# Scan stage: a 32-column row table, a first chunk without GpSimd, stored decays, and an earlier B

**Trace summary.** The page is one execution under the profiler, slowest core; times in us unless marked ns, Lnnn a source line. Parts: engine busy times, 40 slices in busy tenths (PEclk is TensorE's granted clock), DMA queues, the critical chain, the costliest instruction groups (busy, mean ns, idle before and its releaser), DMA issues. The chain is left out here.

```text
span 2596.9 us, 35649 instructions
## 1 busy us (share of the span) xinstructions
PE 2291.6 (88%) x11940; PEld 1677.2 (65%) x11940; DVE 1705.1 (66%) x3337; ACT 1175.1 (45%) x2277; POOL 1218.3 (47%) x1047
## 2 busy tenths in 40 slices
PE   5999968999999999999789999897688889877798
PEld 3766757888888888888757776686232333323587
DVE  5344246777777777777554332777588889898776
ACT  4333125555555555555352331431566465644331
POOL 4121236566665656566331122244467666666342
PEclk8999978999999999999979999998699999999999
DMA  3000010000000000000010000100000000000001
GB/s 102 1 1 1 1 58 1 1 13 2 10 4 12 9 1 1 2 1 1 26 45 1 1 1 1 33 19 28 0 1 1 1 0 1 0 1 1 27 25 33
DMA packets 26121, 30.04 MB, mean 12 GB/s; under 512 B 5697, under 2 KB 23361, under 8 KB 25938
## 3 DMA queue, kind: packets, MB, share of 16 engines
q1 hardware_dynamic: 25938, 27.73, 3.4%
HBM read 25.63 MB, written 2.10 MB: 11 GB/s over the span
## 5 line engine op out<-in xcount | busy, mean ns | idle before, releaser
L1971 POOL TENSOR_TENSOR mamba_state_times_C<-mamba_state,mamba_C_on_all 128x512 f32<-128x512 f32 x256 | 330.4, 1312 | 193.0 <-DVE mamba_state L2414 167.9
L1406 POOL TENSOR_SCALAR attn_prob<-attn_prob,attn_inv_row_sum,attn_step_gate 128x256 f32<-128x256 f32 (+7 forms) x256 | 210.7, 824 | 254.7 <-DVE attn_inv_row_sum L1721 252.5
L103 POOL TENSOR_TENSOR gffn_hiddenT_lo<-gffn_gate_up,gffn_hiddenT_hi 128x512 fp32r<-128x512 f32 x88 | 113.4, 1289 | 444.9 <-ACT gffn_hiddenT_hi L688 444.9
L1632 ACT CAST attn_probT_hi<-banks 128x512 fp32r<-128x512 f32 (+3 forms) x384 | 172.2, 484 | 237.0 <-PE banks L1520 236.9
L2045 PE MATMUL banks<-mamba_state_times_C,all_ident 128*128 128x512 f32 x512 | 263.1, 618 | 8.9 <-POOL mamba_state_times_C L1971 7.1
L103 DVE TENSOR_TENSOR attn_probT_lo<-banks,attn_probT_hi 128x512 fp32r<-128x512 f32 (+3 forms) x384 | 200.1, 549 | 61.0 <-ACT attn_probT_hi L1632 59.1
L1714 DVE TENSOR_REDUCE attn_row_max<-banks 128x1 f32<-128x256 f32 (+7 forms) x256 | 192.2, 751 | 65.9 <-PE banks L1511 65.3
L2251 ACT ACTIVATE banks<-mamba_delta,mamba_A 128x512 f32<-128x512 f32 x256 | 176.6, 691 | 81.3 <-DVE mamba_state L2414 79.9
L1624 ACT ACTIVATE attn_prob<-banks,attn_minus_max 128x256 f32<-128x256 f32 (+7 forms) x256 | 192.3, 751 | 39.6 <-DVE attn_minus_max L1716 39.0
L746 DVE TENSOR_TENSOR gffn_gate_up<-gffn_silu_gate,banks 128x512 f32<-128x512 f32 x88 | 60.5, 687 | 217.7 <-PE banks L642 190.7
L107 PE MATMUL banks<-attn_probT_hi,attn_v_hi 128*128 128x256 f32 (+1 forms) x640 | 184.4, 288 | 15.5 <-DVE attn_probT_lo L103 15.5
(11 more groups left out here) (398 smaller groups left out, 6685.8 us busy)
## 6 DMA issues: line engine op xcount, KB each, us to landing
rffn_w<-in_f_w SPq DMA_DIRECT2D x16, 256.0 KB, 2.8
gffn_raw_w<-in_f_gate_proj_w SPq DMA_DIRECT2D x2, 1408.0 KB, 6.4
gffn_raw_w<-in_f_up_proj_w SPq DMA_DIRECT2D x2, 1408.0 KB, 9.3
gffn_raw_w<-in_f_down_proj_w SPq DMA_DIRECT2D x2, 1408.0 KB, 6.4
all_x<-in_x SPq DMA_DIRECT2D x1, 2048.0 KB, 8.3
attn_wq<-in_at_wq SPq DMA_DIRECT2D x4, 512.0 KB, 4.0
attn_wo<-in_at_wo SPq DMA_DIRECT2D x4, 512.0 KB, 3.8
rffn_w<-in_f_w SPq DMA_DIRECT2D x16, 128.0 KB, 2.7
```

What stands on the lines that cost most here:

```text
L103: return eng.tensor_tensor(lo, value, hi.bitcast(F32), ALU.subtract)
L1406: pl.tensor_scalar(pr, pr, rden[:, n:n + 1], step_gate[:, b, i, h:h + 1], ALU.mult, ALU.mult).then_inc(s_sp, 1)
L1971: pl.tensor_tensor(hc[:, g % HCR, :], h[:, g % HR, :], call[:, g // C % 2, :], ALU.mult).then_inc(s_hc, 1)
```

**Starting point.**

| what | value |
|---|---|
| time, median of 3 | 2595.55 us (2595.1 to 2595.61) |
| profiled execution | 2598.6 us, span 2596.9 us |
| TensorE busy in the span | 2291.6 us (88%) |
| VectorE busy | 1705.1 us (66%) |
| ScalarE busy | 1175.1 us (45%) |
| GpSimd busy | 1218.3 us (47%) |
| scans, VectorE (L2414) | 256, first at 1875.3 us, last at 2407.7 us |

**Task.**

```python
xz = einsum('bld,ed->bel', h, in_proj_w)            # h is the normalised x, two sequences
x, z = xz[:, :512], xz[:, 512:]
x = silu(conv1d(x, conv_w, 4 taps, depthwise) + conv_b)
x_dbl = einsum('bdl,kd->blk', x, x_proj_w)          # dt_lo (16), B (16), C (16)
delta = softplus(dt_lo @ dt_proj_w.T + dt_proj_b)
# for each time t, state is (512 channels, 16):
h = h * exp(delta_t * A) + delta_t * B_t * x_t
y_t = sum(h * C_t, axis=-1)
out = einsum('ble,de->bld', (y + x * D) * silu(z), out_proj_w)
```

**Change tried.** The row table has 32 columns in place of 32 by 128, and the broadcasts read a column with stride zero. In the first chunk VectorE does the normalising, the positive part, one plus and the rounding correction; ScalarE builds half of the convolution diagonals early and half in the first chunk's loop. Ahead of the SiLUs ScalarE computes three more decays into a buffer in SBUF. The broadcast of B stands a unit earlier, and the x_dbl products are spread over four units.

```diff
-        pick = pool.sb("row_to_all", [6 * S, 2 * S, P], BF16)
+        pick = pool.sb("row_pick", [6 * S, 2 * S], BF16)
+        spare = pool.sb("decay_ahead", [P, 3, BLK])
...
-                   31: ("out", 0), 32: ("out", 0), 35: ("dbl", 0), 36: ("dbl", 0),
-                   39: ("dt", 0), 41: ("dt", 1), 43: ("dt", 2), 45: ("dt", 3), 47: ("out", 1), 48: ("out", 1),
-                   51: ("z", 0), 54: ("z", 1), 57: ("z", 2), 60: ("z", 3)}
+                   31: ("out", 0), 32: ("out", 0), 35: ("dbl", 0), 36: ("dbl", 1), 37: ("dbl", 2), 38: ("dbl", 3),
+                   41: ("dt", 0), 43: ("dt", 1), 45: ("dt", 2), 47: ("dt", 3), 49: ("out", 1), 50: ("out", 1),
+                   53: ("z", 0), 56: ("z", 1), 59: ("z", 2), 62: ("z", 3)}
...
+        SILU_AT, AHEAD = 31, 3
+
+        def decay_bank(g):
+
+            first = SILU_AT + 2
+            j = g % U
+            return spare[:, j - first, :] if first <= j < first + AHEAD else bankA[g % 2]
+
+        def decayed_before(g):
+
+            if SILU_AT + 2 <= g % U < SILU_AT + 2 + AHEAD:
+                return g - U
+            old = g - 2
+            while SILU_AT + 2 <= old % U < SILU_AT + 2 + AHEAD:
+                old -= 2
+            return old
...
-                pl.memset(pick[:, :, :], 0.0).then_inc(s_pk, 1)
+                pl.memset(pick[:, :], 0.0).then_inc(s_pk, 1)
                 for part in range(3):
                     pl.wait_ge(s_pk, part + 1)
-                    pl.affine_select(out=pick[:, :, :], in_=pick[:, :, :], pattern=[[-1, 2 * S], [0, P]],
+                    pl.affine_select(out=pick[:, :], in_=pick[:, :], pattern=[[-1, 2 * S]],
                                      compare_op=ALU.not_equal, fill=1.0, base=-2 * S * part,
                                      channel_multiplier=1).then_inc(s_pk, 1)
-                pl.wait_ge(s_rstd, 2)
-                for n in range(1, NBLK):
-                    normalise(n)
                 left_of_hi(0)
                 low(0, 0)
-                for c in range(C):
-                    positive_less(0, c)
...
-                    pe.matmul(bankBC[:, :], pick[:, n, :], bc3[:, ch % 2, :], start=True, stop=True).then_inc(s_B, 1)
+                    pe.matmul(bankBC[:, :], pick[:, n:n + 1].broadcast_to([6 * S, P]), bc3[:, ch % 2, :], start=True, stop=True).then_inc(s_B, 1)
...
                 for c, bank in enumerate((bankY[3], psum[0], psum[1], bankY[0])):
                     steps_product(0, c, bank)
+                turn(1)
...
-                        if j % C == 1 and j > 1:
+                        if j % C == 0 and j:
                             b_on_all(step + 1) if step % S < S - 1 or ch < CHS - 1 else None
...
+                act.wait_ge(s_w[W_CONV], 16)
+                for c in range(C // 2):
+                    diagonals(c)
                 act.wait_ge(s_tr, 1)
...
-                act.wait_ge(s_w[W_CONV], 16)
-                for c in range(C):
-                    for tap in range(TAPS):
-                        ins = act.activation(cwd[:, c, tap, :], consts["ident"][:, :], ACT.Copy, scale=cw[:, c, tap:tap + 1])
-                ins.then_inc(s_cd, 1)
...
-                    if g + 1 < CHS * U:
+                    if g + 1 < CHS * U and not SILU_AT < j <= SILU_AT + AHEAD:
                         decay(g + 1)
...
+                    if ch == 0 and j in (16, 18):
+                        diagonals(C // 2 + (j - 16) // 2)
                     what, which = ACT_JOBS.get(j, (None, 0))
                     if what == "silu":
+                        for more in range(AHEAD):
+                            decay(g + 2 + more)
                         silus(ch, k)
...
+                dve.wait_ge(s_rstd, 2)
+                normalise(1)
+                normalise(2)
...
                 for i in range(2):
-                    rounding(0, i)
+                    first_positive(2 * i, first_steps[2 * i])
+                    first_positive(2 * i + 1, first_steps[2 * i + 1])
+                    first_rounding(i)
+                    first_positive_less(i)
+                normalise(3)
```

More of the change, by code:

```diff
@@ L1874, in mamba @@
+                   53: ("z", 0), 56: ("z", 1), 59: ("z", 2), 62: ("z", 3)}
         ACT_JOBS = {2: ("x", 0), 5: ("x", 1), 8: ("x", 2), 11: ("x", 3),
                     15: ("conv", 0), 20: ("conv", 1), 25: ("conv", 2), 30: ("conv", 3), 31: ("silu", 0),
-                    38: ("dbl", 0), 40: ("dt", 0), 41: ("mid", 0), 42: ("dt", 1), 43: ("exp", 0), 44: ("dt", 2),
-                    45: ("plus", 0), 46: ("dt", 3), 47: ("exp", 1), 49: ("plus", 1), 50: ("log", 0), 53: ("z", 0),
-                    54: ("log", 1), 56: ("z", 1), 59: ("z", 2), 62: ("z", 3)}
@@ L1879, in mamba @@
-        POOL_JOBS = {40: ("left", 0), 43: ("low", 0), 49: ("q", 0), 51: ("q", 1), 54: ("q", 2), 56: ("q", 3)}
-        DVE_JOBS = {32: ("history", 0), 34: ("out", 0), 47: ("t", 0), 50: ("out", 1), 51: ("t", 1), 53: ("delta", 0), 54: ("dx", 0),
-                    58: ("delta", 1), 59: ("dx", 1)}
+                    40: ("dbl", 0), 42: ("dt", 0), 43: ("mid", 0), 44: ("dt", 1), 45: ("exp", 0), 46: ("dt", 2),
+                    47: ("plus", 0), 48: ("dt", 3), 49: ("exp", 1), 51: ("plus", 1), 52: ("log", 0), 55: ("z", 0),
@@ new lines, in mamba @@
+                    56: ("log", 1), 58: ("z", 1), 61: ("z", 2), 63: ("z", 3)}
+        POOL_JOBS = {42: ("left", 0), 45: ("low", 0), 51: ("q", 0), 53: ("q", 1), 56: ("q", 2), 58: ("q", 3)}
+        DVE_JOBS = {32: ("history", 0), 34: ("out", 0), 49: ("t", 0), 52: ("out", 1), 53: ("t", 1), 56: ("delta", 0),
+                    57: ("dx", 0), 61: ("delta", 1), 62: ("dx", 1)}
+        SILU_AT, AHEAD = 31, 3
[3 more added lines that the diff above has]
+            return spare[:, j - first, :] if first <= j < first + AHEAD else bankA[g % 2]
@@ L1911, in _ @@
             def _(pl):
[L1912 to L1920, removed]
                 def left_of_hi(k):
@@ L1999, in convolve, with x_dbl @@
                         ins.then_inc(s_cv, 1)
[L2001 to L2004, removed]
+                def x_dbl(k, bank, c):
+                    ins = pe.matmul(bank[0:ROWS, :], wx[:, c, :], xc[:, k % 2, c, :], start=(c == 0), stop=(c == C - 1))
+                    if c == C - 1:
                         ins.then_inc(s_xd, 1)
@@ L2024, in b_on_all @@
                         pe.wait_ge(s_Cs, step)
-                    pe.matmul(bankBC[:, :], pick[:, n, :], bc3[:, ch % 2, :], start=True, stop=True).then_inc(s_B, 1)
+                    pe.matmul(bankBC[:, :], pick[:, n:n + 1].broadcast_to([6 * S, P]), bc3[:, ch % 2, :], start=True, stop=True).then_inc(s_B, 1)
                 def c_on_all(step):
                     pe.wait_ge(s_db, step + 1)
-                    pe.matmul(bankBC[:, :], pick[:, step % S + S, :], bc3[:, step // S % 2, :], start=True,
-                              stop=True).then_inc(s_C, 1)
+                    pe.matmul(bankBC[:, :], pick[:, step % S + S:step % S + S + 1].broadcast_to([6 * S, P]),
+                              bc3[:, step // S % 2, :], start=True, stop=True).then_inc(s_C, 1)
                 def ysum(g):
@@ L2050, in wait_bank @@
                     before = [PE_JOBS[t] for t in sorted(PE_JOBS) if t < j and PE_JOBS[t] != PE_JOBS[j]]
+                    if PE_JOBS[j][0] == "dbl":
+                        if PE_JOBS[j][1]:
+                            return
                     if k == CHS:
@@ L2087, in job @@
                         if not again:
-                            pe.wait_ge(s_cd, 1)
+                            pe.wait_ge(s_cd, which + 1)
                             pe.wait_ge(s_xe, k * C + which + 1)
@@ L2096, in job @@
                     elif what == "dbl":
-                        if not again:
+                        if which == 0:
                             pe.wait_ge(s_xc, k * C + C)
-                        x_dbl(k, bankX, int(again))
+                        x_dbl(k, bankX, which)
                     elif what == "dt":
@@ L2114, in _ @@
                 pe.wait_ge(s_xe, C)
-                for part in range(2):
-                    pe.wait_ge(s_xc, 2 * part + 2)
-                    x_dbl(0, bankY[2], part)
+                for c in range(C):
+                    pe.wait_ge(s_xc, c + 1)
+                    x_dbl(0, bankY[2], c)
                 pe.wait_ge(s_w[W_DT], 16)
@@ L2126, in _ @@
                     project(0, c, bankY[c - 1], DI, s_zp)
-                for n in range(1, NBLK):
+                for n in range(2, NBLK):
                     turn(n)
@@ L2158, in _, with diagonals @@
             def _(act):
+                def diagonals(c):
+                    for tap in range(TAPS):
+                        ins = act.activation(cwd[:, c, tap, :], consts["ident"][:, :], ACT.Copy, scale=cw[:, c, tap:tap + 1])
+                    ins.then_inc(s_cd, 1)
                 def take_x(k, c, bank):
@@ L2188, in silus, with take_dt @@
```

(64 more changed lines are left out.)

**Effect.** New time over old: 0.9819, so faster.

| | before | after |
|---|---|---|
| median | 2595.32 us (4 runs, 2594.83 to 2595.61) | 2548.76 us (4 runs, 2545.56 to 2550.52) |
| ratio to before, 95% interval | | 0.9819 [0.9802, 0.9836] |
| span of the profiled execution | 2596.9 us | 2545.3 us |
| lead-in: the stage's first standard deviation to the first scan | 1803.0 to 1875.3: 72.3 us | 1795.8 to 1842.5: 46.7 us |
| loop: start of the first scan to start of the last | 1875.3 to 2407.7: 532.4 us | 1842.5 to 2354.8: 512.3 us |

The median fell by 46.6 us, which is 1.8%. The lead-in is taken from ScalarE's first standard deviation of the stage, which the normalising needs. The profile's parts give 25.6 us in the lead-in and 20.1 us in the loop. The profiled execution of after also came to the stage 7.2 us sooner, in stages that the change doesn't touch (its whole span is 51.6 us shorter).

The account below looks back on a forecast made before the run. The scan stage was taken as a lead-in plus 256 scans paced by VectorE. Gains of 26 (lead-in), 16 (stored decays) and 17 us (B's wait) sum to 59, so 2595.5 - 59 = 2536 us, range 2524 to 2553.

Parts of the forecast that it names:

- the lead-in: Scan stage up to its first scan, at 1875.29 us before: first scan expected near 1849, 26 us earlier.
- the table change: Scan loop: VectorE waits 5.86 us at ScalarE's table change, once in each of four chunks, 23 us.
- the gain from the earlier B: Scan loop: with B's broadcast a unit earlier and x_dbl products spread, 17 of VectorE's 27.2 us wait goes.
- The row table: Lead-in: GpSimd's 4096-column selects hold up VectorE's normalising, 12.60 us; a 32-column table saves about 11 us.
- The rest of the lead-in: Lead-in: VectorE's waits of 11.47 and 3.51 us addressed by moving work and diagonals, for about 8 us more VectorE work.
- The stride-zero weight read: TensorE's B and C broadcasts: reading one column with stride zero should cost the same as a dense read.
- the strongest way to a slower kernel: Rival: stride-zero loads cost over half a microsecond more for each of 128 broadcasts, ending near 2605 us; slower 0.02.
- The stored decays: Scan loop: three decays stored ahead of the SiLUs leave about 2 us of each table-change wait, 16 us gained.
- The 65 us of idle time: Scan loop: VectorE's idle time there, counted as 15.9 + 22.3 + 27.2 us.

**Why the forecast held as a whole and missed in the loop.**

The kernel was forecast to fall from 2595.5 us to 2536 us, in a range of 2524 to 2553 us. It took 2548.8 us. The direction, the lead-in and the table change held; the gain from the earlier B was the step that failed.

**The main cause of the 46.6 us.** Two things. The lead-in of the scan stage is 25.6 us shorter (72.3 to 46.7 us), of which 12.1 us came with the short row table alone (that kernel took 2584.6 us). The scan loop is 20.1 us shorter (532.4 to 512.3 us), and all of it is the three decays stored ahead of the SiLUs. Added to the short table alone they took the loop from 530.9 to 510.0 us and the time from 2584.6 to 2562.7 us; with them taken out of the whole change the loop went back to 533.8 us and the time to 2574.8 us. The rest of the change made the loop 2 to 3 us longer, with the stored decays (510.0 to 512.3 us) or without them (530.9 to 533.8 us).

**Some luck in the number.** The sum was 59 us, and its 17 us for the earlier B and the spread products did not come. What is left is 42 us, or 2553.5 us, at the slow end of the range. The time lay well inside because the stored decays gave 5 us more than forecast. The gain is 1.8%, so by a bar of 2% the kernel is about the same and not faster; a chance of 0.97 for faster and 0.01 for same was too sure for a range that itself reached up to 2553 us, a gain of 1.6%.

**The row table: right.** VectorE's four normalising operations took 12.60 us while GpSimd made three selects of 96x4096, 3.83 us each. I took this as VectorE held up, worth about 11 us. With selects of 96x32 (0.21 us each) the same four took 1.38 us. In the trace of before three of the four last 4.05 us each, hardly longer than a select. The Trainium skill, "SBUF — State Buffer", section "SBUF: two separate sides", says that VectorE and GpSimd share one pair of SBUF ports as an exclusive lock held for a whole instruction, which VectorE needs in a two-port mode or with two SBUF inputs. By that rule the 4.05 us are about one select waited out; in which mode the four operations ran no trace here shows.

**The rest of the lead-in: right in size, but not by its terms.** The forecast had the first scan 26 us earlier with the work of GpSimd on VectorE and the diagonals moved away; it came 25.6 us earlier in the stage, 13.5 us of it beyond the table. The terms that it names (11 us for the table, waits of 11.47 and 3.51 us, less 8 us of added work) come to 18 us only; the rest stood in an order of work that was followed through and not written down. The wait of 11.47 us for GpSimd and that of 3.51 us for ScalarE at the first decay are gone. Which of these moves is worth what was not tried.

**The stride-zero weight read: right.** It was said to cost the same as a dense one, with the opposite as the strongest way to a slower kernel. Its load takes 98 ns at the median, as before.

**The stored decays: right mechanism, 16 us forecast, 21 us measured.** Once in a chunk ScalarE is busy with a table change and two SiLUs, and VectorE waited for its next decay. The four waits went from 21.5 us to 3.8 us. That is 17.7 us; the loop gained 3 us more. TensorE, which no longer stands still at the table change, is the part that was not foreseen. In the second chunk of the kernel before it stood for 5.27 us, and the four x_dbl products behind that took 3.65 us at a granted clock of 0.50, its lower level of 1.2 GHz. With the short table and the stored decays it stood for 0.66 us, and they took 1.92 us at 1.00, the level of 2.4 GHz. In this pair of kernels (short table, without and with the stored decays) VectorE's wait for B fell by 6.5 us besides, from 26.4 to 19.9 us. A price was not foreseen either: the stored decays lie in SBUF, and a scan that reads its decay there takes 1.6 us in place of 1.2 us, 4 us over the twelve. With every decay in SBUF the loop took 108.7 us more. The same section of the page, "SBUF — State Buffer" in the Trainium skill, makes the lock hold also for a VectorE instruction with two SBUF inputs against a GpSimd instruction that reads SBUF; by that rule, the trace agrees, and both sides paid: the scan 0.5 us and GpSimd's product 0.56 us each, while the shortest scan still took 1.19 us.

**The earlier B and the spread x_dbl products: 17 us forecast, nothing measured.** This is the step that failed. The forecast read VectorE's 27 us of waiting for B as time that comes back when B comes sooner. B did come sooner: the wait fell to 2 us. But with the stored decays left out, the loop with the earlier B and the spread products was 533.8 us, against 532.4 us before: 24 us less waiting for B had become 25 us more waiting for decays. With only B put back the loop was 512.6 us against 512.3 us, and the medians, 2553.5 and 2548.8 us, have intervals that overlap.

What stands behind the wait for B is ScalarE's next decay. ScalarE runs its work in order, and the copy of C stands ahead of that decay; the copy waits for TensorE's broadcast of C, 137 us over the loop, before and after. At the third state of the first chunk VectorE waited 2.67 us for the decay with B early, and 1.38 us for B and then 1.19 us for the decay with B put back. TensorE spread C 16.4 us after the first scan in both, and had been busy without a gap for more than 12 us. With the copy moved behind the next decay ScalarE's waits for C were 31 us, and the loop fell by 8.9 us to 503.4 us, with 2.05 us of that one wait left. So the wait for B was covered by another that ended at nearly the same time. The order on ScalarE is shown to be 8.9 us of it. That TensorE's work is the limit is shown at that one place, and not for the rest.

Two things stay open. No kernel had the copy of C moved and B late, so what the earlier B is worth with the copy out of the way is not known, and the spread of the x_dbl products was not tried alone. TensorE's granted clock over the loop was 0.95 before, 0.94 with the whole change and 0.91 with the stored decays left out of it, so a slower TensorE may be part of the 25 us.

**Slips in the sum.** The 65 us of idle time counted for the loop held 3.5 us ahead of the first scan, which had already been counted in the lead-in; it moved no term. The wait at the table change was taken as four times 5.86 us, 23 us, though the last was 3.96 us and the four 21.5 us. With 2 us left of each, 23 us gives 15 us and not 16 us.

**What to carry to other kernels.**

An engine's wait is worth what the next wait behind it leaves over: before a wait is priced, look at which operation would be waited for if this one came early, and whether it sits in order behind something that waits on the same slow engine. A wait that one engine takes whole, as at a change of function table, can be bridged with results stored ahead, and that gain did not depend on the rest (20.9 us without the other loop parts, 21.5 us with them). Work that looks free on GpSimd, like the building of a table, can hold VectorE up for as long as it runs.

**What the runs showed of the hardware.**

- Three GpSimd selects of 96x4096 bf16 (3.83 us each) stretched four VectorE operations of 128x256 from 1.38 us to 12.60 us.
- A scan of 128x512 f32 with its decay in a PSUM bank took 1.24 us beside GpSimd's products; with both tensor operands in SBUF it took 1.74 us on the mean and up to 2.40 us, and GpSimd's product went from 1.35 to 1.91 us. Moving a decay out of PSUM to gain a buffer has this price.
- A weight load of one bf16 column repeated with stride zero took 98 ns at the median, as a dense 96x128 one did.
- Four matmuls (128x512 f32 onto 48 columns) took 3.65 us at a granted clock of 0.50, after TensorE had stood still for 5.27 us, and 1.92 us at 1.00, after it had stood for 0.66 us.
